# Expert choices made batch by batch, and a shorter computation of the places in the expert table

### What is the reference?

```python
# B, T, D = 4, 512, 512; E = 32 experts, K = 4 choices a token, 2048 tokens in all
x = x + attention(gru(cond, x))            # 512 steps in sequence, then 4 batches of attention
x2 = causal_depthwise_conv(x, cond)        # 4 taps
logits = x2 @ gate_w.T                     # [2048, 32]
scores = softmax(logits)
tw, ti = top_k(scores, K)
tw = tw / (tw.sum(-1, keepdims=True) + 1e-20)
rg = x2 @ Rg.T; ru = x2 @ Ru.T             # [2048, 128] each
# per expert e, for the tokens that chose it, weighted by tw:
g = silu(rg @ Ug[e].T @ Cg[e].T); u = ru @ Uu[e].T @ Cu[e].T
y += w[e] * ((g * u @ Rd.T) @ Ud[e].T @ Cd[e].T)
out = x + y + shared_ffn(x2)               # rank 128, width 704
```

### What was edited?

The softmax, the top four and the one-hots of a batch are made while the next batch is in its shared stage, one of six parts behind each multiplication of that stage; only those of the last batch follow the end of its own shared stage. The constants of GpSimd are made during the last batch. The masks of the choices are kept with the 16 groups innermost, so that two 128x512 products, one with ones and one with a matrix of zeros and minus ones, and a segmented scan along the groups take the place of the 65 products and of the running sum in 16 steps. A scan and one more product with ones replace the 32x32 and 96x32 comparisons, and block and place come from a shift and a mask of an integer. The 64 one-hots of places are made in eight operations of eight, and those of blocks are 96 wide and not 128.

```diff
@@ -164,39 +164,40 @@
         ixf = cm(MT, 8)
...
-        hot = cm(MT * TOPK, E)
-        hot2 = cm(MT * TOPK, E)
-        msk = cm(MT, E)
-        cmk = cm(MT + 1, E)
+        msk = cm(E, MT)
...
+        assert cm.at <= top + KD * T
+        cm = Carver(top + KD * T)
+        hot = cm(MT * TOPK, E)
+        hot2 = cm(MT * TOPK, E)
         pair_id = cm(MT * TOPK)
         spare_row = cm(NB)
-        choice = cm(TOPK)
-        lt = cm(P)
+        ltm = cm(P)
         ones = cm(P)
+        seg = cm(E, MT)
+        incl = cm(E, MT)
+        pos = cm(E, MT)
         cnt = cm(6, E)
         thr = cm(E, MT)
-        strict = cm(E, E)
-        cmpn = cm(NB, E)
-        pos = cm(MT, E)
-        eotf = cm(NB)
...
@@ -418,32 +422,31 @@
             steps(NT - 2, lambda u: hs_t[:, NT - 2, :, :, :, u], 0)
             steps(NT - 1, lambda u: hs_t[:, NT - 1, :, :, :, u], 1)
+            iz = dict(allow_small_or_imprecise_dtypes=True)
             for b in range(B):
+                if b == 1:
+                    g.iota(iota_e[:], pattern=[[1, E]], base=0, channel_multiplier=0, **iz).then_inc(rq_e, 1)
+                if b == B - 1:
+                    pool.wait_ge(pj_pe, B * NPJ)
+                    g.iota(iota_m[:], pattern=[[P, MT]], base=0, channel_multiplier=0, **iz)
...
+                    g.iota(spare_row[:], pattern=[[P, NB]], base=TOPK + 1, channel_multiplier=1, **iz)
+                    ch2 = Chain(pool, ch_p, ch.n)
+                    g.memset(ones[:], 1.0)
+                    g.memset(seg[:], 1.0)
+                    ch2(g.memset(ltm[:], 0.0))
+                    g.memset(seg[:, :, 0:1], 0.0)
+                    ch2(g.affine_select(out=ltm[:], in_=ltm[:], compare_op=ALU.is_gt, fill=-1.0, base=0,
+                                        pattern=[[1, P]], channel_multiplier=-1))
+                    pool.sem_inc(rq_pool, 1)
                 pool.wait_ge(sy_a, b * QT + QT)
                 pool.dma_start(shx_d[b].rearrange("i p d -> p i d"), shx[:]).then_inc(sx_out, 16)
+            pool.wait_ge(sx_out, 16 * B)
...
-            ch2 = Chain(pool, ch_p, ch.n)
-            iz = dict(allow_small_or_imprecise_dtypes=True)
-            g.iota(iota_e[:], pattern=[[1, E]], base=0, channel_multiplier=0, **iz)
-            g.iota(iota_m[:], pattern=[[P, MT]], base=0, channel_multiplier=0, **iz)
-            g.iota(iota_n[:], pattern=[[1, P]], base=0, channel_multiplier=0, **iz)
-            g.iota(iota_p[:], pattern=[[1, P]], base=0, channel_multiplier=0, **iz)
...
-            g.memset(ones[:], 1.0)
-            g.memset(strict[:], 1.0)
-            ch2(g.memset(lt[:], 1.0))
-            ch2(g.affine_select(out=lt[:], in_=lt[:], compare_op=ALU.is_gt, fill=0.0, base=0,
-                                pattern=[[1, P]], channel_multiplier=-1))
-            ch2(g.affine_select(out=strict[:], in_=strict[:], compare_op=ALU.is_gt, fill=0.0, base=0,
-                                pattern=[[1, E], [-1, E]], channel_multiplier=0))
-            pool.sem_inc(rq_pool, 1)
-
             def gather(u, idx):
@@ -671,16 +674,15 @@
             pe.wait_ge(rq_pool, 1)
-            pe.wait_ge(rq_a, 3)
-            for m in range(MT):
-                mmul(K[0][:, m * E:(m + 1) * E], lt, msk[:, m, :], start=True, stop=False)
-                mmul(K[0][:, m * E:(m + 1) * E], ones, cmk[:, m, :], start=False, stop=True)
-            mmul(K[1][:, 0:E], ones, cmk[:, MT, :], start=True, stop=True).then_inc(rq_pe, 1)
-
-
+            pe.wait_ge(rq_m, 1)
+            flat = lambda ap: ap.rearrange("p e m -> p (e m)")
+            mmul(K[1][:], ones, flat(msk), start=True, stop=True)
+            mmul(K[0][:], ltm, flat(msk), start=True, stop=True).then_inc(rq_pe, 1)
+            pe.wait_ge(past_d, 1)
+            mmul(K[3][:, 0:NB], ones[0:E, :], past[0:E, :], start=True, stop=True).then_inc(past_pe, 1)
             for n in range(MT * TOPK):
                 pe.wait_ge(hot_ok, n + 1)
-                last = mmul(K[2][:, 0:P], at_place[:, n, :], in_block[:, n, :], start=n == 0, stop=n == MT * TOPK - 1)
+                last = mmul(K[2][:, 0:NB], at_place[:, n, :], in_block[:, n, :], start=n == 0, stop=n == MT * TOPK - 1)
             last.then_inc(tab_pe, 1)
@@ -788,7 +790,14 @@
             steps(NT - 1, 1, False)
             for u in range(UE):
                 act.wait_ge(ex_st[u], 16 * NT + 16)
+            def exp_logits(b):
+                act.wait_ge(rx_d, b + 1)
+                rows = s_all[:, b * QT:(b + 1) * QT, :]
+                av(rows, rows, ACT.Exp).then_inc(rx_a, 1)
+
             for b in range(B):
+                if b:
+                    exp_logits(b - 1)
                 for n in range(0, NPJ, 2):
                     act.wait_ge(pj_pe, b * NPJ + n + 1)
                     d = qT[:, n, :] if n < 8 else kT[:, n - 8, :] if n < 16 else vv[:, n - 16, :]
@@ -855,8 +864,7 @@
                     cp(shx[:, i, :], K[4 + i][:]).then_inc(sy_a, 1)
                 act.sem_inc(free_b, 1)
-            act.wait_ge(rq_a, 1)
-            av(s_all[:], s_all[:], ACT.Exp).then_inc(rq_a, 1)
+            exp_logits(B - 1)
             act.wait_ge(tab_pe, 1)
@@ -962,6 +970,46 @@
                 dve.wait_ge(ex_st[u], 16 * NT + 16)
             ch(v.memset(x2T[:, :, 0:3], 0.0))
+            bc = lambda ap, *s: ap.broadcast_to([P, *s])
+            one = lambda ap: ap.rearrange("p (n o) -> p n o", o=1)
+            row = lambda ap: ap.rearrange("p (o n) -> p o n", o=1)
+            rc = Chain(dve, rt_dve)
+
+            def less_max(b):
+                rows = slice(b * QT, (b + 1) * QT)
+                dve.wait_ge(rt_a, b * QT + QT)
+                rc(v.tensor_reduce(rsm[:, 0, rows], lg[:, rows, :], AX.X, ALU.max))
+                v.tensor_tensor(s_all[:, rows, :], lg[:, rows, :], bc(one(rsm[:, 0, rows]), QT, E), ALU.subtract).then_inc(rx_d, 1)
+
+            def choose(b, piece):
+                rows = slice(b * QT, (b + 1) * QT)
+                pairs = slice(b * QT * TOPK, (b + 1) * QT * TOPK)
+                if piece == 0:
+                    dve.wait_ge(rx_a, b + 1)
+                    rc(v.tensor_reduce(rsm[:, 1, rows], s_all[:, rows, :], AX.X, ALU.add))
+                    rc(v.reciprocal(rsm[:, 2, rows], rsm[:, 1, rows]))
+                    rc(v.tensor_tensor(s_all[:, rows, :], s_all[:, rows, :], bc(one(rsm[:, 2, rows]), QT, E), ALU.mult))
+                elif piece == 1:
+                    for m in range(b * QT, (b + 1) * QT):
+                        last = v.max(mx8[:, m, :], s_all[:, m, :])
+                    rc(last)
+                elif piece == 2:
+                    for m in range(b * QT, (b + 1) * QT):
+                        last = v.max_index(ix8[:, m * 8:(m + 1) * 8] if len(ix8.shape) == 2 else ix8[:, m, :], mx8[:, m, :], s_all[:, m, :])
+                    rc(last)
+                elif piece == 3:
+                    v.tensor_copy(ixf[:, rows, :], ix8[:, b * QT * 8:(b + 1) * QT * 8].rearrange("p (m n) -> p m n", n=8) if len(ix8.shape) == 2 else ix8[:, rows, :])
+                    rc(v.tensor_reduce(rsm[:, 3, rows], mx8[:, rows, 0:TOPK], AX.X, ALU.add))
+                    rc(v.tensor_scalar(rsm[:, 3, rows], rsm[:, 3, rows], 1e-20, None, ALU.add))
+                elif piece == 4:
+                    dve.wait_ge(rq_e, 1)
+                    rc(v.reciprocal(rsm[:, 1, rows], rsm[:, 3, rows]))
+                    v.tensor_tensor(tw[:, rows, :], mx8[:, rows, 0:TOPK], bc(one(rsm[:, 1, rows]), QT, TOPK), ALU.mult)
+                    rc(v.tensor_tensor(hot[:, pairs, :].rearrange("p (m k) e -> p m k e", k=TOPK), iota_e.rearrange("p (o n e) -> p o n e", o=1, n=1).broadcast_to([P, QT, TOPK, E]),
+                                       ixf[:, rows, 0:TOPK].rearrange("p m (k o) -> p m k o", o=1).broadcast_to([P, QT, TOPK, E]), ALU.is_equal))
+                elif piece == 5:
+                    rc(v.tensor_reduce(msk[:, :, rows], hot[:, pairs, :].rearrange("p (m k) e -> p e m k", k=TOPK), AX.X, ALU.add))
+
             NCA = NU + 9 + KD * 3
             for b in range(B):
                 lk = Chain(dve, at_dve, b * NCA)
@@ -1042,82 +1090,54 @@
                     for k in range(1, 4):
                         ins = v.scalar_tensor_tensor(yT[:, c, :], x2T[:, c, k:k + T], condT[:, c, k:k + 1], yT[:, c, :], ALU.mult, ALU.add)
                         ins.then_inc(y_ok, 1) if k == 3 else lk(ins)
+                less_max(b)
                 for m in range(SFP // P):
                     dve.wait_ge(sl_ok, b * 6 + m + 1)
                     v.tensor_tensor(shh[:, m, :], sgl[:, m % 2, :], K[6 + m % 2][:], ALU.mult).then_inc(sh_ok, 1)
+                    if b:
+                        choose(b - 1, m)
                 assert lk.n <= NCA, lk.n
                 for _ in range(NCA - lk.n):
                     dve.sem_inc(at_dve, 1)
                 dve.sem_inc(free_b, 1)
+            for piece in range(6):
+                choose(B - 1, piece)
+            dve.sem_inc(rq_m, 1)
             ch = Chain(dve, ch_d, ch.n)
```

(140 more changed lines are left out.)

### What does the profiler show before the change?

How to read it: one execution, slowest core, us unless ns; L and a number is a source line. 1 busy time by engine, 2 the same in 40 slices (tenths; PEclk the granted TensorE clock), 3 DMA queues, 4 the chain that set the end, 5 groups by cost and what they waited for, 6 DMA issues and landing times.

```text
span 3277.9 us, 140963 instructions
## 1 busy us (share of the span) xinstructions
PE 2879.1 (88%) x61724; PEld 2168.3 (66%) x61724; DVE 1648.5 (50%) x6826; ACT 1102.0 (34%) x5057; POOL 700.9 (21%) x2811
## 2 busy tenths in 40 slices
PE   7999999999999999999999987987987976599990
PEld 6787787777877878877877544454454443477770
DVE  3565665655655655655656254063163174722225
ACT  2333333333333333333333152151151151033330
POOL 1222222222222222222222100000000000056550
PEclk9999999999999999999999998978978988699995
DMA  5101010010101010100100000000000000198888
GB/s 222 44 22 44 26 41 25 26 44 22 44 26 44 22 44 26 43 23 31 35 22 30 23 1 20 13 1 20 13 1 20 13 1 20 33 320 313 301 266 304
DMA packets 52570, 211.83 MB, mean 65 GB/s; under 512 B 7026, under 2 KB 9106, under 8 KB 49042
## 3 DMA queue, kind: packets, MB, share of 16 engines
q1 hardware_dynamic: 36242, 157.04, 13.4%
q0 software_dynamic: 13440, 41.98, 3.8%
q10 hardware_dynamic: 2304, 4.20, 0.3%
HBM read 146.56 MB, written 56.62 MB: 62 GB/s over the span
## 4 chain that ended last, share of the span: by engine, by line
PE 40%; DVE 30%; issue 11%; ACT 8%; POOL 7%; DMA 4%; POOLq 0%; SPq 0%; DVEq 0%; ACTq 0%
PE banks L494 12%; PE banks L580 8%; DVE arena L935 5%; ACT arena L753 3%; POOL arena L409 3%; ACT arena L760 3%; POOL arena L411 3%; DVE arena L943 3%; DVE arena L955 3%; DVE arena L939 3%; PE banks L706 3%; DVE arena L946 3%; DVE arena L950 2%; PE banks L592 2%; DVE arena L944 2%
## 5 line engine op out<-in xcount | busy, mean ns | idle before, releaser
L494 PE MATMUL banks<-arena 128*4 128x128 f32 x49152 | 1541.4, 273 | 86.6 <-issue 20.8
L494 PEld LDWEIGHTS banks<-arena 128*4 128x4 f32 x49152 | 1227.4, 87 | 369.8 <-DVE arena L955 203.4
L753 ACT ACTIVATE arena<-arena 128x16 f32<-128x16 f32 x512 | 116.2, 227 | 765.7 <-DVE arena L939 765.7
L935 DVE STREAM_TRANSPOSE arena<-banks 128x128 f32<-128x128 f32 x512 | 163.4, 319 | 406.1 <-PE banks L494 406.1
L500 PE MATMUL banks<-arena 128*32 128x128 f32 (+2 forms) x7208 | 338.3, 297 | 19.5 <-issue 11.8
L736 ACT ACTIVATE arena<-banks 128x512 f32<-128x512 f32 (+5 forms) x457 | 194.1, 431 | 372.8 <-PE banks L646 112.7
L580 PE MATMUL banks<-arena 128*128 128x512 f32 x640 | 275.7, 593 | 1.8 <-POOL arena L413 1.4
L407 POOL TENSOR_TENSOR arena<-arena 128x8 f32<-128x8 f32 x512 | 107.9, 211 | 656.4 <-ACT arena L753 642.7
L500 PEld LDWEIGHTS banks<-arena 128*32 128x32 f32 x7208 | 215.4, 111 | 22.8 <-issue 21.0
L580 PEld LDWEIGHTS banks<-arena 128*128 128x128 f32 x640 | 121.3, 190 | 154.0 <-issue 153.1
L955 DVE TENSOR_TENSOR_SCAN arena<-arena 128x16 f32<-128x16 f32 x512 | 98.8, 193 | 221.0 <-POOL arena L411 221.0
(11 more groups left out here) (195 smaller groups left out, 3784.2 us busy)
## 6 DMA issues: line engine op xcount, KB each, us to landing
arena<-comb_d SPq DMA_DIRECT2D x96, 640.0 KB, 6.8
arena<-experts_dram SPq DMA_DIRECT2D x32, 800.0 KB, 6.6
comb_d<-arena SPq DMA_DIRECT2D x32, 640.0 KB, 3.6
arena<-y_d SPq DMA_DIRECT2D x16, 1024.0 KB, 8.2
arena<-attn_w_dram SPq DMA_DIRECT2D x1, 6144.0 KB, 32.9
arena<-x_blocks_dram SPq DMA_DIRECT2D x16, 256.0 KB, 6.6
arena<-x_columns_dram SPq DMA_DIRECT2D x4, 1024.0 KB, 6.0
shx_d<-arena POOLq DMA_DIRECT2D x4, 1024.0 KB, 4.7
```

What stands on the lines that cost most here:

```text
L494: last = mmul(group(n, j), h[:, u % 2, k // 2, :, 1].rearrange("p (b q) -> p b q", q=2)[:, :, k % 2], grouped(whh[:, k, n * D:(n + 1) * D] ...
L753: av(sig1[:, :, 2], pre1, ACT.Sigmoid).then_inc(A_in, 1)
L935: v.transpose(turned1[:].rearrange("p f b q -> p f q b"), in_chunks(K[0])).then_inc(turned_1, 1)
```

### How fast was the old version?

| | |
|---|---|
| time, median of 3 | 3283.63 us |
| the profiled execution: its time, and its span | 3279.66 us, 3277.9 us |
| PE busy, of the span | 2879.1 us, 88% |
| DVE busy | 1648.5 us, 50% |
| ACT busy | 1102.0 us, 34% |
| POOL busy | 700.9 us, 21% |
| last copy of the last shared output (ACT L736) begins | 2768.20 us |
| first gather of the block loop (POOL L449) begins | 2860.79 us |

### What was predicted before the run?

The 92 us from the last batch's last copy to the first gather, with nothing overlapping, lie wholly on the path; 7 + 3.5 + 11.5 + 25 + 3.5 = 50.5 us remain, about 41 us go: 3242 us, range 3236 to 3250.

### Did it help?

The edit saved 1.5% of the run time.

The changed kernel takes 3235.68 us, the median of four runs (3223.51 to 3239.14), against 3282.64 us of the kernel before (3276.88 to 3285.18), whose median now comes from four runs and not from three. The ratio is 0.9853, with a 95% interval of 0.9823 to 0.9882: 47 us less by the medians, and 39 to 58 us by the interval. The profiled executions differ by 42.2 us, from a span of 3277.9 us to one of 3235.7 us. Each trace shows one execution, so it can place 42 us and not the other 5.

What follows compares the result with a forecast made beforehand.

Steps and rivals of the forecast that it cites:

- Choices: Last batch's choices after the final copies: without the running sum, a quarter of the work plus fixed costs, 7 of 20.9 us.
- Counts: Counting in the routing stage: two wide products on TensorE take 3 to 4 us in place of 14.5 us.
- Places: VectorE in the routing stage: large comparisons go, 2048-element product and sum stay, scan and two sums come; 11.5 for 23.2 us.
- One-hots: 64 one-hot pairs: eight wide operations 9.8 us, 64 narrower ones 14.5 us, TensorE trailing; 25 us for 29.5 us.
- Table: Table arithmetic between the one-hot pairs and the first gather: stays 3.5 us.
- The other stages: Shared stages lengthen by under 1 us in sum; the block loop, bound by gathers and weight loads, keeps its length.
- The strongest way to the other side: Added parts break the shared-stage pipeline and interleaved layouts slow wide operations several times: all 41 us back, about 3292 us; slower 0.01.

### Why was the prediction right about the change and too narrow in its range?

**The main cause.** The kernel is faster because the routing stage, in which nothing overlaps and in which every operation therefore lies on the path, shrank from 92.0 us to 52.1 us: 39.9 of the 42.2 us between the two profiled spans. The prediction said that 92 us would become 50.5 us; it took 1.6 us too much away.

**Choices, forecast 7 us in place of 20.9 us.** From the end of the last copy to the last mask it takes 6.3 us (2766.49 to 2772.82): 1.6 us of table load and exponential on ScalarE and 4.7 us on VectorE, whose operations now run on four groups of tokens and not on 16. The mechanism was right, and the term 0.7 us too large. The running sum in 16 steps (3.6 us before) is gone as well.

**Counts, forecast 3 to 4 us in place of 14.5 us.** Measured 4.1 us (2772.82 to 2776.88), 0.6 us above the 3.5 us of the sum, at a granted clock of 0.50, the lower level of 1.2 GHz. In the kernel before, the narrow products also ran at 0.50, one every 0.43 us; the two of 128x512 took 1.9 to 2.0 us each. The narrow ones are 33 by the code and by the trace (66 instructions, two to a product, in 14.3 us), and not 65, as the description of the kernel has it; the forecast used their measured 14.5 us, so the miscount entered no number of it.

**Places, forecast 11.5 us in place of 23.2 us.** Measured 12.5 us, so this term was 1 us too small. The forecast let the product of masks and positions over 2048 elements stay and gave it no price of its own. It is one operation now, but one operand is read with a step of 16 elements, and it took 3.60 us. Sixteen small operations on contiguous data did the same work in 3.32 us before, so making this one wide saved nothing. By the Trainium skill, SBUF — State Buffer, section "Door 1: The DMA port swizzle", full bandwidth needs at least two consecutive accesses to the same 16 bytes, and each access that crosses to a new line pays a penalty. The trace agrees in direction, with a step of 64 bytes: 1.76 ns an element here, 1.09 ns in the 3072-element comparison of before (3.36 us). The kernel before held the same sign: its sum over four choices, read with a step of 32 elements, took 3.62 us for 2048 elements, and a sum over 2048 contiguous elements took 2.29 us (the first writes 512 results, the second 64). No run here changes the step alone, so the layout as the cause of the slower rate is argued from these pairs and not shown.

The scan over 512 elements adds another 0.5 us: 1.22 us, where a two-operand operation of that size takes 0.69 us. By the Trainium skill, DVE: opcode table, instruction layouts, handler registers and perf-mode slots, section "6. Datapath and trigger behaviour", the built-in scan runs at half throughput. The trace agrees: from 32 to 512 elements the scan grew from 224 to 1220 ns, 2.08 ns an element, and the two-operand operation from 191 to 691 ns, 1.04 ns an element.

**One-hots, forecast 25 us in place of 29.5 us.** Measured 25.1 us. The wide operation over eight places costs 1.13 us, 0.14 us a place, where a single one held VectorE for about 0.20 us; making the others 96 columns wide and not 128 brought 0.02 us each. The forecast took 14.5 us for 64 of the narrow kind at 0.23 us, which make 14.7 us, and measured are 0.24 us each, 15.4 us; the wide ones took 9.0 us and not 9.8 us, and the two differences nearly cancel. TensorE stayed behind VectorE, as forecast, and its granted clock was 1.00 from 2797 on.

**Table, forecast 3.5 us.** Measured 4.2 us, from the last matmul to the first gather. The arithmetic is the same 3.2 us; the gap from the last number to the first gather grew from 0.3 to 1.0 us. The trace names no wait for 0.81 us of that gap, so its cause is open.

**The other stages, forecast to stay.** Three shared stages took 0.14 us more each, where under 1 us in sum was forecast, and the block loop with the final sum took 417.1 us in both traces. For these stages the forecast held.

**Where it failed: the range, 3236 to 3250 us around 3242.** The median is 3235.68 us, 6.3 us under the centre and 0.3 us under the low end. The routing stage is not the cause, as it gave back less than forecast. The step that failed is the one that put all the rest of the kernel at no change: under 1 us for the shared stages, nothing for the block loop, and nothing at all for the GRU and the attention. The median is 48.0 us below the 3283.63 us from which the forecast started, and the routing stage gave 39.9 us, so 8.1 us came from elsewhere. Of these, 1.0 us is the fourth run of the kernel before, which moved its median to 3282.64 us. Another 2.3 us stand in the two traces: the GRU took 2.3 us more and the four batches 4.6 us less in sum, with 6.6 us less in the attention of the third batch, where the granted clock differed. The added parts cost 0.4 us. The last 4.8 us, between the medians' 47.0 us and the traces' 42.2 us, have no cause that the two traces show.

How much of the 8.1 us belongs to the change stays open. The four runs of the changed kernel span 15.6 us, more than the whole range of 14 us, and the median hangs on the shortest: without the 3223.51 us it would be 3237.58 us, inside the range. The mean granted clocks of the runs of 3239.14, 3237.58, 3233.78 and 3223.51 us were 0.951, 0.952, 0.952 and 0.954. That fits a clock that differs between executions as the source of the spread, but four runs do not show it. As a ratio, the forecast 3242 / 3283.63 = 0.9873 lies within the measured interval of 0.9823 to 0.9882.

**The strongest way to the other side did not occur.** It wanted the added parts to break the pipeline of the shared stages, and the interleaved layouts to run several times slower. The first cost 0.4 us in all; of the second, the one operation named above was about 1.6 times slower an element, and not several times. Its end at 3292 us does not follow from its own terms either: giving back all 41 us ends at about 3283 us, and 3292 us needs another 9 us that it does not price.

### What carries over to other kernels?

Look for the stretch in which engines take turns: there busy time is elapsed time, and its price can be added up from the rows operation by operation, here to 2 us in 40. Work that needs only one batch goes into the pauses of the next one, as long as each part is shorter than its pause; 0.16 us to spare was enough. When many small operations become one wide one, count what the new layout does to its inner step, since one operation with a step of 16 elements took as long as 16 instructions had. And do not take the range from the uncertainty of the sum alone: an attention stage whose only new work was one exponential on ScalarE differed by 6.6 us between two executions. Three runs of the kernel before spanned 3.5 us, a fourth made it 8.3 us, and four runs of the changed kernel spanned 15.6 us, so a few runs can understate the spread.

### What was not expected of the hardware?

The same stretch, from the start of a batch's projection to the first transposition of its heads, took 169.4, 171.6 and 163.0 us in the second, third and fourth batch before, and 169.2, 165.0 and 163.2 us after, with the same instructions on TensorE in each. For the third batch the granted clock stands beside it: before, a 10 us window at 0.50 with TensorE busy for all of it, behind a window in which it had been busy 6.86 of 10 us at 0.85; after, 0.77 in the window that answers to it, and 1.00 ahead of that. I read this as TensorE becoming the bottleneck for a few microseconds at the lower level; one execution of each kernel does not show what made the clock differ. The 16 router products of a batch, behind a pause of 3.8 us, took 8.0 us or 9.7 to 10.6 us, in either kernel, with no change of the pause.
